# Unread products, work moved to ScalarE and a new step order in a two-layer kernel

## What was changed

- Sparse steps: the hidden products of the first sparse step (q = 8) are put behind the output of the last dense step, on all engines. The transposes of received tokens are placed anew. SyncE lets two loads be under way. A sparse output is made in two pairs of tiles in two banks, and each pair is scaled and sent back by itself.
- Serial chain: ScalarE takes the projections of chunks 0 and 1 out of PSUM (two tiles in one instruction), squares them, and takes both key halves and one query half of the first group; the bias comes in by a one-row product of TensorE instead of VectorE's addition. VectorE norms chunk 0 ahead of the statistics of chunk 1. Both chunks' hash terms are GpSimd's. The two operations of the queries' bits are moved ahead of the scales.
- `keep_busy(n)` puts n half-precision products of 512 columns, whose result nobody reads, into TensorE's order at four places: 56, 6, 6 and 12.

```diff
-    def send_back(pool, j, outs, done):
-        for i in range(TPC):
-            nc.gpsimd.indirect_dma_start(
-                out=g.returned[:, :], out_offset=bass.IndirectOffsetOnAxis(ap=back_row[:, j, i:i + 1], axis=0),
-                in_=outs[:, i * C:(i + 1) * C], in_offset=None).then_inc(done, 16)
+    def send_back(pool, j, i, outs, done):
+        nc.gpsimd.indirect_dma_start(
+            out=g.returned[:, :], out_offset=bass.IndirectOffsetOnAxis(ap=back_row[:, j, i:i + 1], axis=0),
+            in_=outs[:, i * C:(i + 1) * C], in_offset=None).then_inc(done, 16)
...
             if j >= 3:
                 sp.wait_ge(sent_l_ready, j - 2)
-            sp.dma_start(cm.dispatched[j % 3], g.sent[j * CAP:(j + 1) * CAP, :].rearrange("(t p) c -> p t c", p=P)).then_inc(sent_in, 16)
-            sp.wait_ge(sent_in, 16 * (j + 1))
+            if j >= 2:
+                sp.wait_ge(sent_in[j % 2], 16 * (j // 2))
+            sp.dma_start(cm.dispatched[j % 3], g.sent[j * CAP:(j + 1) * CAP, :].rearrange("(t p) c -> p t c", p=P)).then_inc(sent_in[j % 2], 16)
...
-            pool.wait_ge(out_used, FULL + j + 1)
-            ro.send_back(pool, j, cm.expert_out[j % 2], returned_in[j % 2])
-
-    def turned_in(q, part):
-
-        if part == 0:
-            return (q + 2 - FULL, q + 3 - FULL) if FULL <= q + 2 < FULL + 2 else (0, 0)
-        return (q + 3 - FULL, q + 4 - FULL) if FULL + 2 <= q + 3 < STEPS else (0, 0)
+            for pair in range(PAIRS):
+                pool.wait_ge(out_used, done_of(FULL + j, pair))
+                for i in range(2):
+                    ro.send_back(pool, j, 2 * pair + i, cm.expert_out[j % 2], returned_in[j % 2])
+
+    def turned_behind_out(q):
+
+        return [q - FULL + 2] if FULL - 2 <= q < FULL else []
+
+    def turned_at_end(q):
+
+        return [q - FULL + 3] if FULL - 1 <= q < STEPS - 3 else []
...
+    PAIRS = 2
+
+    def done_of(q, pair=PAIRS - 1):
+
+        return q + 1 if q < FULL else FULL + (q - FULL) * PAIRS + pair + 1
...
     def out_tensor(pe, q):
-        e = expert(q)
         pe.wait_ge(hl_ready, (q + 1) * HC)
-        if q >= 2:
-            pe.wait_ge(out_used, q - 1)
-        for i in range(TPC):
-            tok = slice(i * P, (i + 1) * P)
-            for k in range(HC):
-                w2 = slice(H + k * P, H + (k + 1) * P)
-                for j, (lhs, rhs) in enumerate(((hh, g.w0h), (hh, g.w0l), (hl, g.w0h))):
-                    last = nc.tensor.matmul(out_bank(q)[:, tok], lhs[:, q % 2, k, tok], rhs[:, e, w2],
-                                            start=(k == 0 and j == 0), stop=(k == HC - 1 and j == 2))
-        last.then_inc(out_ready, 1)
+        if q < FULL:
+            if q >= 2:
+                pe.wait_ge(out_used, q - 1)
+            for i in range(TPC):
+                last = out_products(q, i, out_bank(q)[:, i * P:(i + 1) * P])
+            last.then_inc(out_ready, 1)
+            return
+        for pair in range(PAIRS):
+            pe.wait_ge(out_used, FULL - 1 + pair if q == FULL else done_of(q - 1, pair))
+            for i in range(2):
+                last = out_products(q, 2 * pair + i, pair_bank(pair)[:, i * P:(i + 1) * P])
+            last.then_inc(out_ready, 1)
 
     def begin_tensor(pe):
         hidden_tensor(pe, 0)
 
     def tensor(pe, beside):
         for q in range(STEPS):
-            if q < STEPS - 1:
+            if q < STEPS - 1 and q != FULL - 1:
                 hidden_tensor(pe, q + 1)
             beside(pe, q, 0)
-            for j in range(*turned_in(q, 0)):
-                turn_sent(pe, j)
             out_tensor(pe, q)
             beside(pe, q, 1)
-            for j in range(*turned_in(q, 1)):
+            for j in turned_behind_out(q):
+                turn_sent(pe, j)
+            if q == FULL - 1:
+                hidden_tensor(pe, q + 1)
+            for j in turned_at_end(q):
                 turn_sent(pe, j)
...
     def out_vector(dve, q):
-        dve.wait_ge(out_ready, q + 1)
         if q >= FULL:
             j = q - FULL
             if j >= 2:
                 dve.wait_ge(returned_in[j % 2], 16 * TPC * (j // 2))
-            for i in range(TPC):
-                last = nc.vector.tensor_scalar(cm.expert_out[j % 2][:, i * C:(i + 1) * C], out_bank(q)[:, i * C:(i + 1) * C],
-                                               ro.weight[:, j, i:i + 1], None, ALU.mult)
-            last.then_inc(out_used, 1)
+            for pair in range(PAIRS):
+                dve.wait_ge(out_ready, done_of(q, pair))
+                for i in range(2):
+                    t = 2 * pair + i
+                    last = nc.vector.tensor_scalar(cm.expert_out[j % 2][:, t * C:(t + 1) * C], pair_bank(pair)[:, i * C:(i + 1) * C],
+                                                   ro.weight[:, j, t:t + 1], None, ALU.mult)
+                last.then_inc(out_used, 1)
             return
+        dve.wait_ge(out_ready, q + 1)
...
             pj.hash_terms(pool, 0)
+            pj.hash_terms(pool, 1)
             pj.hash_root(pool, 0)
...
             pj.take_x(act, 0, pb[:, 6, :])
+            pj.take_projection(act, 0, (pb[:, 7, :], pb[:, 0, :]))
             pj.take_x(act, 1, pb[:, 1, :])
+            pj.take_projection(act, 1, (pb[:, 2, :], pb[:, 3, :]))
+            for half in range(T // CH):
+                pr.take_first(act, True, half, pb[:, 2 * half + 1, :])
+            pr.take_first(act, False, 1, pb[:, 2, :])
...
             pj.collect(dve, 0)
             pj.stats(dve, 0)
             pj.collect(dve, 1)
+            pj.norm(dve, 0)
             pj.stats(dve, 1)
-            pj.norm(dve, 0)
             pj.norm(dve, 1)
-            pj.take_qkv(dve, 0, 0, pb[:, 7, :])
-            pj.take_qkv(dve, 0, 1, pb[:, 0, :])
             pj.norms(dve, 0)
-            pj.take_qkv(dve, 1, 0, pb[:, 2, :])
-            pj.take_qkv(dve, 1, 1, pb[:, 3, :])
             pj.hashes(dve, 0)
             pj.norms(dve, 1)
             pj.longest_tokens(dve, 0)
-            pj.hash_terms_here(dve, 1)
+            pj.hashes(dve, 1)
             pj.longest_heads(dve, 0, pb[:, 7, :])
-            pj.hashes(dve, 1)
+            pj.bits_of_queries(dve, 0)
             pj.scales(dve, 0)
...
             pr.last_q(dve)
-            for half in range(T // CH):
-                pr.take_k(dve, 0, half, pb[:, 2 * half + 1, :])
-            for half in range(T // CH):
-                pr.take_q(dve, 0, half, pb[:, 2 * half, :])
+            pr.take_q(dve, 0, 0, pb[:, 0, :])
...
+            def keep_busy(n):
+
+                for i in range(n):
+                    nc.tensor.matmul(pb[:, 5, :], g.w0h[:, 0, 0:P], g.w0h[:, 1, 0:CH], start=True, stop=True)
+
             ex.tensor(pe, beside)
+            pe.wait_ge(ex.out_used, ex.ALL)
+            keep_busy(56)
             pj.turn_x(pe, 0, pb[:, 6, :])
             pj.turn_x(pe, 1, pb[:, 1, :])
             pj.qkv(pe, 0, 0, pb[:, 7, :])
             pj.qkv(pe, 0, 1, pb[:, 0, :])
             pj.qkv(pe, 1, 0, pb[:, 2, :])
             pj.qkv(pe, 1, 1, pb[:, 3, :])
+            keep_busy(6)
+            pe.wait_ge(pj.qkv_used, pj.taken(1, 2))
             pj.turn_longest(pe, 0, pb[:, 7, :])
+            keep_busy(6)
             pj.spread_scales(pe, 0, pb[:, 7, :])
+            keep_busy(12)
             pj.counts(pe, 0, pb[:, 7, :])
-            pe.wait_ge(pj.qkv_used, 4)
...
     def norms(dve, c):
         sq = squares(c).rearrange("p (g n d) -> p g n d", g=HG, d=DH)
-        link(dve)(nc.vector.tensor_tensor(sq, of_chunk(g.q, c), of_chunk(g.q, c), ALU.mult))
+        if c < CPB:
+            dve.wait_ge(qkv_used, taken(c, 1))
+        else:
+            link(dve)(nc.vector.tensor_tensor(sq, of_chunk(g.q, c), of_chunk(g.q, c), ALU.mult))
         link(dve)(nc.vector.tensor_reduce(of_chunk(nsq, c), sq, AX.X, ALU.add))
...
     def qkv(pe, c, pair, ps):
         pe.wait_ge(xT_ready, c + 1)
-        if 2 * c + pair >= 2:
-            pe.wait_ge(qkv_used, 2 * c + pair - 1)
+        if c == CPB:
+            pe.wait_ge(qkv_used, taken(CPB - 1, 2))
+        elif c > CPB:
+            pe.wait_ge(qkv_used, taken(c - 1, pair))
         for i in range(2):
-            t = 2 * pair + i
-            last = nc.tensor.matmul(ps[:, i * 2 * C:(i + 1) * 2 * C], xT[:, c % 2, t * P:(t + 1) * P], w_T[:, :], start=True, stop=True)
+            t, to = 2 * pair + i, ps[:, i * 2 * C:(i + 1) * 2 * C]
+            if c < CPB:
+                nc.tensor.matmul(to, one_row, brow[:, 0:2 * C], start=True, stop=False)
+            last = nc.tensor.matmul(to, xT[:, c % 2, t * P:(t + 1) * P], w_T[:, :], start=(c >= CPB), stop=True)
         last.then_inc(qkv_ready, 1)
+
+    def take_half(act, c, pair, j, ps):
+
+        b, t0 = c // CPB, (c % CPB) * TPC + 2 * pair
+        dst = (g.q, g.v)[j][:, b * HG:(b + 1) * HG, t0:t0 + 2, :, :].rearrange("p g t h d -> p g t (h d)")
+        act.wait_ge(qkv_ready, 2 * c + pair + 1)
```

(116 more changed lines are left out.)

## What the kernel has to compute

```python
# layer 0, second part: 8 experts, each token goes to 2 of them
topv, topi = jax.lax.top_k(softmax(xt @ wg), 2)
disp = disp.at[topi, pos_c].add(xk)                       # 512 tokens for each expert
h = jax.nn.relu(einsum('ecm,emh->ech', disp, w1) + b1)
y = einsum('ech,ehm->ecm', h, w2) + b2
x = _layernorm(x + sum(gate * y[topi, pos_c]))
# layer 1, attention: 16 heads of 8 channels
qk = x @ qk_w.T + qk_b
v = x @ v_w.T + v_b
norms = norm(qkh, axis=-1); max_norm = max(norms, axis=2)  # over the tokens of a batch
xk = qkh * (0.75 / max_norm);  nk2 = sum(xk * xk)
hq = [q_unit, 0, 0] @ hash_a >= 0
hk = [xk, 0.5 - nk2, 0.5 - nk2 * nk2] @ hash_a >= 0
scores = qkh @ qkh.T / sqrt(8) + where(hq == hk, 0, -10000)
x = _layernorm(x + softmax(scores) @ vh)
# then a gated feed-forward part with 8 experts of width 512
```

## Baseline

| what | value |
|---|---|
| time, median of 3 (lowest to highest) | 777.25 us (776.96 to 779.26) |
| profiled execution, its own time | 774.74 us |
| its span in the trace | 773.0 us |
| mean granted TensorE clock | 0.945 |
| busy TensorE, VectorE, ScalarE, GpSimd | 669.5, 532.7, 525.2, 119.7 us |

### One profiled run, no edit

How to read it: one execution, slowest core, us unless ns; L and a number is a source line. 1 busy time by engine, 2 the same in 40 slices (tenths; PEclk the granted TensorE clock), 3 DMA queues, 4 the chain that set the end, 5 groups by cost and what they waited for, 6 DMA issues and landing times.

```text
span 773.0 us, 12437 instructions
## 1 busy us (share of the span) xinstructions
PE 669.5 (87%) x4283; PEld 311.4 (40%) x4283; DVE 532.7 (69%) x1153; ACT 525.2 (68%) x813; POOL 119.7 (15%) x137
## 2 busy tenths in 40 slices
PE   5788867988914599888969999999999999999996
PEld 2456545765712223222223333333333334444442
DVE  3999867767827854566456777666676777776775
ACT  5765545757800399999958778778778875566553
POOL 2533315751642100000000000000000000000000
PEclk9998979999966599999989999999999999999999
DMA  7900000122131211111100000000000000000000
GB/s 224 289 1 1 1 7 32 51 60 61 46 105 38 82 37 47 42 42 42 42 5 1 1 1 2 1 0 1 1 1 14 2 1 1 0 15 1 0 14 15
DMA packets 34614, 25.65 MB, mean 33 GB/s; under 512 B 2245, under 2 KB 30456, under 8 KB 34552
## 3 DMA queue, kind: packets, MB, share of 16 engines
q1 hardware_dynamic: 32760, 21.10, 9.4%
q0 software_dynamic: 1792, 3.74, 1.5%
HBM read 16.27 MB, written 8.57 MB: 32 GB/s over the span
## 4 chain that ended last, share of the span: by engine, by line
PE 49%; issue 7%; ACT 6%; DVE 3%; POOL 0%; POOLq 0%; DVEq 0%; ACTq 0%
PE pb L2655 18%; PE pb L2173 11%; PE pb L2675 9%; ACT ex_scores L1974 6%; PE pb L2167 5%; PE pb L1702 2%; PE pb L2155 1%; DVE w1l L2020 1%; PE pb L1546 0%; DVE x L2013 0%; DVE w1h L2017 0%; DVE fd_stats L2466 0%; PE pb L2530 0%; PE pb L1537 0%; ACT x L1395 0%
## 5 line engine op out<-in xcount | busy, mean ns | idle before, releaser
L1974 ACT ACTIVATE ex_scores<-pb 128x1024 f32<-128x1024 f32 x256 | 244.1, 1037 | 40.8 <-PE pb L2167 39.5
L2173 PE MATMUL pb<-ex_scores,va 128*32 128x512 f32 x1024 | 138.0, 612 | 0.0
L2655 PE MATMUL pb<-xh,w1h 128*128 128x512 f16 x256 | 97.1, 379 | 0.4 <-DVE xl L2458 0.3
L2655 PE MATMUL pb<-xh,w1l 128*128 128x512 f16 x256 | 97.0, 379 | 0.0
L2655 PE MATMUL pb<-xl,w1h 128*128 128x512 f16 x256 | 97.0, 379 | 0.0
L2620 DVE TENSOR_TENSOR fd_hl<-ex_scores,fd_hh 128x512 f16<-128x512 f32 x128 | 87.2, 681 | 0.1
L2608 DVE SCALAR_TENSOR_TENSOR ex_scores<-ex_scores,pb 128x512 f32<-128x512 f32 x63 | 43.4, 688 | 59.1 <-ACT ex_scores L2577 58.8
L2167 PE MATMUL pb<-qT,kT 32*128 32x512 f32 x512 | 66.6, 509 | 16.9 <-ACT ex_scores L1974 11.5
L2583 ACT ACTIVATE fd_hh<-ex_scores 128x512 f16<-128x512 f32 x128 | 79.7, 622 | 1.1 <-DVE ex_scores L2603 1.1
L2571 ACT ACTIVATE ex_scores<-pb 128x512 f32<-128x512 f32 x65 | 38.8, 597 | 51.1 <-PE pb L2655 51.0
L2603 DVE SCALAR_TENSOR_TENSOR ex_scores<-pb,ex_scores 128x512 f32<-128x512 f32 x65 | 44.9, 691 | 34.5 <-PE pb L2655 27.0
(11 more groups left out here) (350 smaller groups left out, 1137.4 us busy)
## 6 DMA issues: line engine op xcount, KB each, us to landing
raw<-in_L_ffn_w_dram SPq DMA_DIRECT2D x16, 256.0 KB, 5.7
returned_rows<-upto SPq DMA_DIRECT2D x1, 2112.0 KB
at_raw<-in_L_ffn_Wg_dram SPq DMA_DIRECT2D x8, 256.0 KB, 2.7
at_raw<-in_L_ffn_Wu_dram SPq DMA_DIRECT2D x8, 256.0 KB, 3.1
at_raw<-in_L_ffn_Wd_dram SPq DMA_DIRECT2D x8, 256.0 KB, 3.8
sent_rows<-upto SPq DMA_DIRECT2D x1, 1584.0 KB
rows_x<-in_L_attn_x_dram SPq DMA_DIRECT2D x4, 256.0 KB, 2.8
hT<-returned_rows SPq DMA_DIRECT2D x4, 256.0 KB, 3.8
```

The lines of the kernel that those rows point to most:

```text
L1974: nc.scalar.activation(ex_of(u)[:, 2 * pair:2 * pair + 2, :], slot(n), ACT.Exp).then_inc(exp_done, 1)
L2173: last = nc.tensor.matmul(ps[h * AUG:(h + 1) * AUG, :], va[:, G % 2, kt, h, :], ex_of(u)[:, h, :], start=(kt == 0), stop=(kt == GT - 1))
L2655: last = nc.tensor.matmul(ps, lhs[:, bass.ds(e, 1), w], rhs[:, x], start=(i == 0), stop=(i == 2))
```

## Expected

No engine was taken as full where the change acts: engines wait for one another, then a serial chain runs partly at half clock. Sparse steps -4.5, chain -0.5, attention -1.5 give -6.5 us: 770.7 us, range 765.5 to 775.5.

## Timing with the edit

Run time went up by 1.4%.

| | before | after |
|---|---|---|
| time, median (lowest to highest), 3 runs each | 777.25 us (776.96 to 779.26) | 788.34 us (788.34 to 788.37) |
| ratio, 95% interval | | 1.0145 (1.0112 to 1.0179) |
| span of the profiled execution | 773.0 us | 786.6 us |
| mean granted TensorE clock | 0.945 | 0.946 |
| busy TensorE, VectorE, ScalarE | 669.5, 532.7, 525.2 us | 701.9, 525.5, 530.1 us |

The kernel became 1.45% slower. Over later executions the kernel before took between 773.93 and 779.54 us; its profiled one, at 774.74 us, lies near the lower end, so the spans differ by more (13.6 us) than the medians do (11.1 us).

A forecast was written before the change was run, and what follows sets the result against it.

The forecast's parts named there:

- Sparse steps, -4.5 us: Sparse steps up to the last send: first send-back about 4 us sooner, sending by pairs about 0.5 us more; -4.5 us.
- Chain up to the maximum over tokens, +2 us net: Serial chain to the maximum: doubled products and later norm against VectorE's additions and squares saved; +2 us net.
- The later norm: Serial chain: the second norm comes about 1.3 us later, passed on to the first projection by TensorE's order.
- the added bias products: Projection of both chunks: bias products double the number of products; four had taken 2.98 us; within the +2 us.
- Behind the maximum, -2.5 us: Chain after the maximum: bits done in a wait, copies on ScalarE, transposes at full clock return about 2.5 us.
- Attention at full clock, -1.5 us: Attention's start: ScalarE's idle 1.70 us before its seventh exponential and part of the first group's delay go; about -1.5 us.
- What stands ahead is passed on to the end: Whole kernel: the gains stand ahead of everything that follows, so all -6.5 us is kept.
- The way to the other side, named in the forecast: Serial chain: clock falls after 56 products, costing 7 us against a 2 us sparse gain; 782 us; slower, chance 0.05.

## Looking back

### Why the prediction failed: the bias products kept the clock at half speed

The forecast was 770.7 us (765.5 to 775.5 us), faster with a chance of 0.87; measured were 788.34 us against 777.25 us, ratio 1.0145 (1.0112 to 1.0179).

**The main cause of the outcome is the bias that was moved from VectorE into eight one-row products of TensorE.** With these products alone taken out, which leaves out the bias in q and v of the first batch, the kernel took 771.7 us, 0.994 of the time before. The chain, from the first collect of the mixture's results to the attention's first scores, took 33.90 us before and 47.76 us after the change. It splits up as follows:

| kernel | chain | step |
|---|---|---|
| before | 33.90 us | |
| changed, no bias products | 34.55 us | +0.65: all the other moves |
| changed, 128-row copies in their place (no bias, projection doubled) | 37.55 us | +3.00: twice the products 2.2, queries' transposes at half clock 0.9 |
| changed, one-row products | 47.76 us | +10.21: every second product feeds one row |

The last step has two parts. At half clock a product in the alternation of one-row and 128-row ones takes 1.15 us from start to start against 0.86 us among 128-row ones, and 16 times 0.29 us are 4.6 us. In the alternation the weight loads stood idle for 0.65 us ahead of each product; among 128-row products the next load ran beside the product ahead of it. The other 5.6 us are the rest, and go with the clock: it stayed at 0.50 up to 261.3 us, although TensorE worked nearly without a gap from 237.5 us on, while with 128-row products it rose at 240.3 us. With TensorE brought to the projection at full clock by 88 and 12 unread products, the clock fell to 0.50 in the middle of the alternating products, and the chain took 43.14 us. With the bias brought in by 128-row products of the identity, whose data are mostly zeros, the chain took 40.44 us. So neither the number of products nor their zeros kept the clock down. Whether the single row does it or the change between two forms is not shown.

The Trainium skill says on the page "TensorE: Matmul & The Clock Gate", section "What's actually happening", that "the default state is throttled, and activity releases the throttle". The traces agree for the unread products (the clock rose 2.3 us behind the first of them) and for the 128-row ones (2.3 us); for the alternating ones they show 0.50 from 238.5 to 259 us with TensorE busy but for one wait. For the 1.15 us there is a possible reason in the Trainium skill, page "TensorEngine Tiling (Array Packing)", section "Key Properties": changing the tiling mode drains TensorE. No run here shows whether a one-row product changes the mode.

Point by point:

- *Sparse steps, -4.5 us.* Right: -5.1 us in the changed kernel, -4.8 us with this part alone, which made the kernel 771.98 us, 0.9942 of before (0.991 to 0.9974).
- *Chain up to the maximum over tokens, +2 us net.* **This is the step that failed:** it was +14.4 us (18.82 us before, 33.20 after, from the first collect). The later norm put the projection 1.4 us later, near the 1.3 us of the forecast; the projection itself took 20.7 us instead of 5.4; what follows it, with VectorE's additions and squares gone, took 1.9 us instead of 4.2. The term that was mis-sized is the added bias products. The forecast priced them by the four products that took 2.98 us. Those lay across a rise of the clock, and the products to be added had one row instead of 128, a form for which no row was there. Without the bias products the step was 20.87 us, +2.05 us, so the forecast's +2 us was used up before any bias product was added. It had missed a wait of 2.17 us by ScalarE's order, in which the copy of chunk 1's x stands behind all takes of chunk 0; the clock fell behind that wait, and chunk 1's four products took 3.23 us instead of 2.02.
- *Behind the maximum, -2.5 us.* The gain was mis-sized: it was -0.5 us (15.08 to 14.56 us). The key transposes did run at full clock, 1.10 us instead of 1.94, but the clock fell again at 271.6 us, ahead of the query transposes, which took 1.97 us as before. Without the bias products these took 1.09 us, and the gain was 1.4 us.
- *Attention at full clock, -1.5 us.* Wrong: after the twelve unread products TensorE had 0.49 and 1.10 us of work and then 2.18 us of waiting, the attention began at 0.50, and ScalarE's idle 1.70 us ahead of its seventh exponential stood there again. The stretch behind the first scores was 510.91 us against 510.30 us.
- *What stands ahead is passed on to the end.* Right, by the same two numbers: the part behind the first scores changed by 0.6 us only.
- *The way to the other side, named in the forecast: the clock falls after the first 56 products, doubled projections at half speed, unread products in the way; 782 us.* The clock did fall and the projections did run at half speed, but at 7 us the price was about half of the chain's 13.9 us, and 0.05 was a low chance for being slower. The 56 products had no part in it: without them the kernel took 788.23 us and the chain the same 47.76 us. Nor did the later ones stand in front of wanted work for long: the transpose of the maxima began 0.15 us behind the maximum's end.

All in all the serial chain's part of the change gained nothing even without the bias products: the chain was 0.65 us longer, and the kernel's 771.7 us is that of the sparse steps' change alone (771.98 us).

The 4.1 us by which the first stretch, whose work was not changed, was late are part of the difference of the two profiled spans. Among the eight kernels traced the last scatter came at 163.37 to 167.49 us. Single executions of the kernel before spread over 5.6 us. How much of the measured 11.1 us is this stretch can't be said.

### What to carry to other kernels

A cheap operation taken from another engine is not cheap on TensorE because it is small: here a product of one row took as long from start to start as the 128-row one beside it (1.15 us), slowed the 128-row products in turn with it, and the clock stayed at half speed through the whole projection, 20 us. If a bias must come in through TensorE in a stretch where the clock matters, bring it by a product of all rows (identity times the bias on all partitions took 7.3 us off the chain, which gave 778.71 us against 777.55 us for the kernel before) or, better by these runs, leave it on VectorE (771.98 us with the sparse steps' change alone). And before unread products are added to keep a clock up, look in the trace at the instructions between them and the work that is to profit: 56 of them, 12 us of TensorE, moved nothing, because they ended 6.4 us ahead of the first transposes, and the clock had fallen 3.3 us behind their end.

### What the runs showed of the hardware that was not expected

- TensorE, at work with hardly a gap at full clock, was put to half clock: in the run with 88 and 12 unread products, alternating one-row and 128-row products began at 237.65 us and the clock fell from 1.00 to 0.50 at 242.6 us.
- A single-precision product of 256 columns took 0.43 us at full and 0.86 us at half clock among 128-row products, but 0.63 and 1.15 us when every second one had one row; in that alternation the weight loads stood idle for 0.33 and 0.65 us ahead of each product.
- The granted clock in the first 50 us, in code that is the same, was 1.00 in one trace and 0.69 in another over the same 10 us, and TensorE's later work there shifted by about 3 us with it.
